# First MLP only for the chosen experts, through expert-sorted blocks of 256 rows

**Profiler page.** One profiled execution on the slowest core, in us unless ns is written; L12 is line 12 of the kernel. 1 busy time (PEld: TensorE's weight loads), 2 busy tenths in 40 slices (PEclk: granted clock), 3 DMA queues, 4 the chain that ended last, 5 costly groups with the idle time before them and its releaser, 6 DMA issues.

```text
span 919.3 us, 16609 instructions
## 1 busy us (share of the span) xinstructions
PE 816.2 (89%) x5448; PEld 633.8 (69%) x5448; DVE 564.8 (61%) x1107; ACT 399.4 (43%) x702; POOL 377.4 (41%) x312
## 2 busy tenths in 40 slices
PE   2889989889989889989889999788999984999996
PEld 1677835768744768754768753667888873888885
DVE  6678823467832486841576841549787696656755
ACT  3352275343266434257344257243534432533532
POOL 5433323333313253323253314213554435656756
PEclk9999999979999999999999999988999997999998
DMA  5301100101100011000000000040100001011110
GB/s 168 127 1 35 36 1 1 48 0 36 36 1 1 3 46 36 23 13 1 3 0 36 1 19 1 1 161 18 34 17 17 18 1 46 2 68 50 41 45 23
DMA packets 11704, 27.88 MB, mean 30 GB/s; under 512 B 1920, under 2 KB 4352, under 8 KB 11392
## 3 DMA queue, kind: packets, MB, share of 16 engines
q1 hardware_dynamic: 9344, 23.99, 7.4%
q0 software_dynamic: 576, 2.10, 0.7%
q10 hardware_dynamic: 1728, 0.98, 0.4%
HBM read 16.57 MB, written 2.10 MB: 20 GB/s over the span
## 4 chain that ended last, share of the span: by engine, by line
PE 69%; DVE 10%; issue 8%; ACT 6%; POOL 4%; DMA 1%; ACTq 1%; DVEq 0%; POOLq 0%; SPq 0%
PE PS L408 44%; PE PS L1332 4%; PE PS L1297 4%; ACT union L847 3%; PE PS L1432 3%; PE PS L1453 2%; PE PS L1322 2%; PE PS L1295 2%; PE PS L1309 2%; POOL hid_l L486 1%; PE PS L1282 1%; PE PS L614 1%; DVE oTs L1119 1%; DMA gb_s<-bias_f_dram 1%; DVE hid_t L480 1%
## 5 line engine op out<-in xcount | busy, mean ns | idle before, releaser
L486 POOL TENSOR_TENSOR hid_l<-hid_t,hid_h 128x512 fp32r<-128x512 f32 x96 | 132.3, 1380 | 283.2 <-ACT hid_h L473 282.9
L408 PE MATMUL PS<-xTh,Wh 128*128 128x512 f32 x384 | 166.9, 435 | 19.0 <-DVE hid_t L480 14.1
L408 PE MATMUL PS<-xTh,Wl 128*128 128x512 f32 x384 | 154.5, 402 | 0.0
L408 PE MATMUL PS<-xTl,Wh 128*128 128x512 f32 x384 | 154.1, 401 | 0.0
L473 ACT ACTIVATE hid_h<-hid_t 128x512 fp32r<-128x512 f32 x96 | 60.6, 631 | 178.0 <-DVE hid_t L480 141.8
L498 DVE SCALAR_TENSOR_TENSOR acc<-PS,comb,acc 128x256 f32<-128x256 f32 x256 | 108.8, 476 | 41.7 <-PE PS L408 38.1
L408 PE MATMUL PS<-Wh,hid_h 128*128 128x256 f32 x384 | 115.3, 300 | 11.1 <-POOL hid_l L486 11.1
L480 DVE TENSOR_TENSOR hid_t<-hid_t,PS 128x512 f32<-128x512 f32 x96 | 65.8, 686 | 81.4 <-PE PS L408 79.9
L467 ACT ACTIVATE hid_t<-PS 128x512 f32<-128x512 f32 x96 | 57.2, 595 | 133.4 <-PE PS L408 132.8
L408 PE MATMUL PS<-Wl,hid_h 128*128 128x256 f32 x384 | 109.7, 286 | 0.0
L408 PE MATMUL PS<-Wh,hid_l 128*128 128x256 f32 x384 | 109.3, 285 | 0.0
(11 more groups left out here) (225 smaller groups left out, 1617.7 us busy)
## 6 DMA issues: line engine op xcount, KB each, us to landing
wraw<-w_ffn_dram SPq DMA_DIRECT2D x9, 768.0 KB, 4.3
wraw<-w_moe_dram SPq DMA_DIRECT2D x8, 384.0 KB, 3.1
acc<-x_dram SPq DMA_DIRECT2D x4, 512.0 KB, 6.4
xc_h<-xTh SPq DMA_DIRECT2D x4, 512.0 KB, 3.2
xc_l<-xTl SPq DMA_DIRECT2D x4, 512.0 KB, 3.8
traw<-w_tern_dram SPq DMA_DIRECT2D x1, 2048.0 KB, 9.6
xd_h<-xTh SPq DMA_DIRECT2D x4, 512.0 KB, 3.2
xd_l<-xTl SPq DMA_DIRECT2D x4, 512.0 KB, 3.8
```

The source lines that it names most:

```text
L408: ins = eng.matmul(psum, lhs, rhs, start=first and n == 0, stop=last and n == 3 * len(pairs) - 1)
L486: eng.tensor_tensor(hid_l[n % 2][m][:, :], hid_t[h % 2][:, :], hid_h[n % 2][m][:, :].bitcast(F32), ALU.subtract).then_inc(s["lo_done"], 1)
```

**Timings so far.**

| what | value |
|---|---|
| median of three runs | 921.76 us |
| profiled execution: span | 919.3 us |
| TensorE (PE) busy | 816.2 us (89%) |
| VectorE (DVE) busy | 564.8 us (61%) |
| ScalarE (ACT) busy | 399.4 us (43%) |
| GpSimd (POOL) busy | 377.4 us (41%) |
| chain that ended last | PE 69%, DVE 10%, issue 8%, ACT 6%, POOL 4% |
| moved by DMA | 27.88 MB, mean 30 GB/s |

**Computes.**

```python
x = L0_attn_x                              # (4, 512, 256)
xn = _layernorm(x)
x = x + _L0_attn_ref(xn, ...) + _L0_ffn_ref(xn, ...)
xn = _layernorm(x)
x = x + _L1_attn_ref(xn, ...) + _L1_ffn_ref(xn, ...)

def _expert_ffn(x, w1, wg, w2):            # 256 -> 256 -> 256
    return jax.nn.silu(x @ w1) * (x @ wg) @ w2
def _L0_ffn_ref(x, W1, Wg, W2, Ws1, Wsg, Ws2, gate_w, gate_b, biases):
    output = _expert_ffn(x, Ws1, Wsg, Ws2)                    # shared expert
    gate_probas = jax.nn.softmax(x @ gate_w + gate_b, axis=-1)
    _, topk_idxs = jax.lax.top_k(gate_probas + biases, 3)     # 3 of 7 experts
    topk_probas = jnp.take_along_axis(gate_probas, topk_idxs, axis=-1)
    topk_probas = topk_probas / jnp.sum(topk_probas, axis=-1, keepdims=True)
    for e in range(7):
        w_e = jnp.sum(topk_probas * (topk_idxs == e), axis=-1)
        output = output + _expert_ffn(x, W1[e], Wg[e], W2[e]) * w_e[..., None]
    return output
```

**Modification.** The shared expert runs over all tokens in 8 blocks of 256, in the first body. Each token's three choices are given places in a list sorted by expert, each expert's part padded to whole blocks of 256 rows: 30 blocks at most (`ROUTED`). In the first body the routed weights are split once and written to DRAM (`w_split`), the list in DRAM (`x_sort`) is zeroed, and GpSimd writes the tokens' rows to their places by 48 indirect DMAs. The three other bodies run ten blocks each: SyncE loads a block's rows and its expert's split weights, TensorE transposes the rows, the block goes through gate, linear and back, VectorE copies the result out of PSUM, and SyncE writes it to `y_sort`. During the second MLP GpSimd gathers the results back by 48 indirect DMAs, and VectorE adds them to `acc` with their weights. In the second MLP itself the arithmetic is as before.

```diff
+BT = 256
+NRT, TOP = 7, 3
+SHARED = B * L // BT
+ROUTED = (B * L * TOP + NRT * (BT - 1)) // BT
+PER_BODY = ROUTED // (B - 1)
+assert PER_BODY * (B - 1) == ROUTED and PER_BODY % 2 == 0 and SHARED % 2 == 0
+UP, DN = 4 * HF, 2 * HF
...
-SLOTS = 50
-PLACES = dict(w1=0, w2=32, start=1, qkv=1, rope=4, split0=5, split1=3, qt=(2, 5, 7), p1=(1, 3, 5, 7, 9),
-              p0=0, negm=2, mt=(2, 4), av=1, ot=1, ao=2, wo=1)
...
+STEPS_FIRST, STEPS_REST = 3 * SHARED + 2, 3 * PER_BODY + 2
+PLACES_FIRST = dict(start=2, qkv=1, rope=4, split0=4, split1=2, qt=(5,), p1=range(3, 44, 6), negm=2, mt=(), av=0, ot=1,
+                    ao=0, wo=1)
+PLACES_REST = dict(start=2, qkv=1, rope=4, split0=4, split1=3, qt=(2, 6), p1=range(2, 44, 5), negm=2, mt=(4,), av=0,
+                   ot=1, ao=1, wo=1)
+SPLITS = {("split", 0): 0, ("qt", 0): 1, ("p1", 0): 2, ("p1", 11): 3, ("p1", 22): 4, ("p1", 33): 5, ("mt", 3): 6}
...
+        def pe_rows(eng, b, n):
+            r = PER_BODY * (b - 1) + n
+            eng.wait_ge(rows_in[n % 2], loads(b, n))
+            eng.wait_ge(FS["xt_done"], r + 1)
+            for k in range(DK):
+                for i in range(2):
+                    ins = eng.transpose(XTB[:, k * BT + i * P:k * BT + (i + 1) * P],
+                                        xs[n % 2][:, i * D + k * P:i * D + (k + 1) * P], idf[:, :])
+            ins.then_inc(FS["xt_full"], 1)
+        def pe_gate(eng, b, n):
+            u = ffn_unit(b, n)
+            if not isinstance(b, int):
+                eng.wait_ge(FS["xt_done"], PER_BODY * (b - 1) + n + 2)
+                eng.wait_ge(up_in[n % 2], loads(b, n))
+            elif n == 0:
+                eng.wait_ge(FS["split"], 1)
+            least(eng, FS["silu"], u)
+            pe_ffn_up(eng, b, n, 0, GB).then_inc(FS["g_full"], 1)
+        def pe_lin(eng, b, n):
+            least(eng, FS["t_done"], ffn_unit(b, n))
+            pe_ffn_up(eng, b, n, 1, UB).then_inc(FS["u_full"], 1)
+        def pe_ffn_up(eng, b, n, j, bank):
+            (wh, wl), (xh, xl) = ffn_up_view(b, n), ffn_x(b, n)
+            for m in range(2):
+                cols = slice(m * P, m * P + P)
+                ins = three(eng, bank[:, m * BT:(m + 1) * BT],
+                            [(wh[:, j, k, cols], wl[:, j, k, cols], xh[k], xl[k]) for k in range(DK)])
+            return ins
+        def pe_ffn_down(eng, b, n):
+            u = ffn_unit(b, n)
+            eng.wait_ge(FS["lo_done"], u + 1)
+            least(eng, FS["o_free"], u)
+            if not isinstance(b, int):
+                eng.wait_ge(dn_in[n % 2], loads(b, n))
+            wh, wl = ffn_dn_view(b, n)
+            for i in range(2):
+                tok = [slice(m * BT + i * P, m * BT + (i + 1) * P) for m in range(2)]
+                ins = three(eng, OB[:, i * D:(i + 1) * D],
+                            [(hid_h[n % 2][:, tok[m]], hid_l[n % 2][:, tok[m]], wh[:, m, :], wl[:, m, :])
+                             for m in range(2)])
+            ins.then_inc(FS["o_full"], 1)
...
+        def act_rows_hi(eng, b, n):
+            eng.wait_ge(FS["xt_full"], PER_BODY * (b - 1) + n + 1)
+            eng.wait_ge(FS["u_full"], ffn_unit(b, n) - 1)
+            eng.activation(xs_h[n % 2][:, :], XTB[:, :], ACT.Copy).then_inc(FS["xt_hi"], 1)
+        def dve_rows_lo(eng, b, n):
+            eng.wait_ge(FS["xt_hi"], PER_BODY * (b - 1) + n + 1)
+            eng.tensor_tensor(xs_l[n % 2][:, :], XTB[:, :], xs_h[n % 2][:, :].bitcast(F32), ALU.subtract)\
+               .then_inc(FS["xt_done"], 1)
...
+        def dve_ffn_out(eng, b, n):
+            eng.wait_ge(FS["o_full"], ffn_unit(b, n) + 1)
+            eng.wait_ge(y_out2[n % 2], loads(b, n))
+            eng.tensor_copy(ys[n % 2], OB[:, :]).then_inc(FS["o_free"], 1)
+        def dve_shared_add(eng, n):
+            eng.wait_ge(FS["o_full"], n + 1)
+            mine = acc[:, 2 * n:2 * n + 2, :]
+            eng.tensor_tensor(mine, mine, OB[:, :].rearrange("p (t d) -> p t d", d=D), ALU.add)\
+               .then_inc(FS["o_free"], 1)
...
+        def dve_gathered(eng, b, t):
+            eng.wait_ge(gath_in[t % GATHERS], 16 * (T // GATHERS * b + t // GATHERS + 1))
+            eng.wait_ge(XM["acc_done"], 16 * b + 2 * ((2 * t + 1) // 4) + 2 + 2)
+            w = wsel[:, bass.ds(b, 1), t:t + 1].rearrange("p o t -> p (o t)")
+            eng.scalar_tensor_tensor(out=acc[:, t, :], in0=gath[t % GATHERS], scalar=w, in1=acc[:, t, :],
+                                     op0=ALU.mult, op1=ALU.add).then_inc(FS["g_added"], 1)
+        def pool_gather(eng, b, t):
+            g = T * b + t
+            if g >= GATHERS:
+                eng.wait_ge(FS["g_added"], g - GATHERS + 1)
+            eng.indirect_dma_start(out=gath[t % GATHERS], out_offset=None, in_=y_sort,
+                                   in_offset=bass.IndirectOffsetOnAxis(ap=slot_i[:, b, t:t + 1], axis=0))\
+               .then_inc(gath_in[t % GATHERS], 16)
...
+        def bodies1(eng):
+            yield 0, BODY_FIRST
+            with eng.Fori(1, B) as b:
+                yield b, BODY_REST
...
+            link(eng.scalar_tensor_tensor(out=slot_of, in0=along(first_blk, [P, T, E]), scalar=float(BT),
+                                          in1=rank[:, 0:T, 0:E], op0=ALU.mult, op1=ALU.add))
+            for k in range(TOP):
+                link(eng.scalar_tensor_tensor(out=mine, in0=gsc[:, :, 0:E], scalar=float(k), in1=slot_of,
+                                              op0=ALU.is_equal, op1=ALU.mult))
+                link(eng.tensor_reduce(slot_f[:, k, :], mine, AX.X, ALU.add))
+            eng.tensor_copy(slot_i[:, :, :], slot_f[:, :, :]).then_inc(FS["slots_ready"], 1)
+            link(eng.tensor_tensor(last_blk, first_blk, n_blk, ALU.add))
+            link(eng.tensor_tensor(late_, across(jth, [P, ROUTED, E]), along(last_blk, [P, ROUTED, E]), ALU.is_ge))
+            link(eng.tensor_reduce(gsl[:, 0:ROUTED], late_, AX.X, ALU.add))
+            eng.tensor_scalar(blk_i, gsl[:, 0:ROUTED], float(E - 1), None, ALU.min)\
+               .then_inc(FS["blocks_ready"], 1)
+            for k in range(TOP):
+                link(eng.scalar_tensor_tensor(out=mine, in0=gsc[:, :, 0:E], scalar=float(k), in1=comb[0][:, :, 0:E],
+                                              op0=ALU.is_equal, op1=ALU.mult))
+                link(eng.tensor_reduce(wsel[:, k, :], mine, AX.X, ALU.add))
...
+        def act_ffn_weights(eng, e):
+            eng.wait_ge(FS["raw_in"], 16 * (e + 2))
+            if e >= 1:
+                eng.wait_ge(FS["w_out"], 32 * e)
+            q = 1 if e < 0 else 0
+            eng.activation(Wu[q][:, 0:UP], wraw[:, 0:UP], ACT.Copy)
+            eng.activation(Wd[q][:, 0:DN], wraw[:, UP:UP + DN], ACT.Copy).then_inc(FS["w_hi"], 1)
+        def ffn_weights_lo(eng, e):
+            q = 1 if e < 0 else 0
+            eng.wait_ge(FS["w_hi"], e + 2)
+            eng.tensor_tensor(Wu[q][:, UP:2 * UP], wraw[:, 0:UP], Wu[q][:, 0:UP].bitcast(F32), ALU.subtract)
+            eng.tensor_tensor(Wd[q][:, DN:2 * DN], wraw[:, UP:UP + DN], Wd[q][:, 0:DN].bitcast(F32), ALU.subtract)\
+               .then_inc(FS["split"], 1)
...
+            def load_raw(e):
+                sp.dma_start(wraw, w_ffn[e]).then_inc(FS["raw_in"], 16)
+            def store_weights(e):
+                sp.wait_ge(FS["split"], e + 2)
+                sp.dma_start(w_split[e, :, 0:2 * UP], Wu[0][:, :].bitcast(F32)).then_inc(FS["w_out"], 16)
+                sp.dma_start(w_split[e, :, 2 * UP:], Wd[0][:, :].bitcast(F32)).then_inc(FS["w_out"], 16)
...
+            def load_rows(r):
+                if r >= 2:
+                    sp.wait_ge(FS["xt_full"], r - 1)
+                sp.dma_start(xs[r % 2], x_sort[r * BT:(r + 1) * BT].rearrange("(p i) d -> p (i d)", i=2))\
+                  .then_inc(rows_in[r % 2], 16)
+            def load_up(r, e):
+                if r >= 1:
+                    sp.wait_ge(FS["u_full"], SHARED + r - 1)
+                sp.dma_start(Wu[r % 2][:, :].bitcast(F32),
+                             w_split[bass.ds(e, 1), :, 0:2 * UP].rearrange("o p c -> p (o c)")).then_inc(up_in[r % 2], 16)
+            def load_down(r, e):
+                if r >= 1:
+                    sp.wait_ge(FS["o_full"], SHARED + r - 1)
+                sp.dma_start(Wd[r % 2][:, :].bitcast(F32),
+                             w_split[bass.ds(e, 1), :, 2 * UP:].rearrange("o p c -> p (o c)")).then_inc(dn_in[r % 2], 16)
+            def store_out(r):
+                sp.wait_ge(FS["o_free"], SHARED + r + 1)
+                sp.dma_start(y_sort[r * BT:(r + 1) * BT].rearrange("(p i) d -> p (i d)", i=2), ys[r % 2])\
+                  .then_inc(y_out2[r % 2], 16)
+            load_raw(NRT)
             sp.wait_ge(tr_done, DK)
             load_columns((xc_h, xc_l), 0, xc_in)
-            sp.wait_ge(tr_done, 2 * B)
-            with sp.Fori(0, B - 1) as b:
-                load_expert(sp, 0, b, 1)
-                sp.wait_ge(a_full[0], RING1.full(b, ("qkv", NT - 1)))
```

(253 more changed lines are left out.)

327 lines of the change are left out of this document (176 added, 151 removed).

**Forecast.** The prediction took TensorE to bound the first layer's four bodies, with 69% of the chain that ended last. From 921.8 us it took 94 saved and added 43 given back: 871 us, between 835 and 905 in 8 cases of 10.

**Effect.** The kernel now needs 9.2% more time.

The changed kernel takes 1,007.1 us (median of four runs, 1,002.9 to 1,010.7) against 922.8 us before: 1.092 times as long, interval 1.087 to 1.096.

What follows compares the result with a forecast made beforehand.

Steps and rivals of the forecast that it cites:

- The pace and number of matmuls: First MLP: 768 wide and 768 narrow matmuls, 273 us, become 38 blocks of 36 narrow ones, 164 us; TensorE loses 94 us.
- All of it on the path as it stands: First layer's four bodies: TensorE bounds them, so all 94 us it loses come off the kernel's path before give-backs.
- 10 us for attention's own waits: First layer's bodies: with less MLP work to fill in, attention's waits on ScalarE and VectorE show, giving back 10 us.
- 8 us for the 48 gathered additions: Second MLP: 48 additions of about 0.48 us, 23 us on VectorE busy for 61% of the span, put 8 us on the path.
- 20 us for the blocks' transfers: Three bodies with routed blocks: 5 to 7 us of transfers per block against 4.7 us of TensorE lose 7 us each.
- 5 us for slots and splits in the first body: First body: assigning slots and splitting the weights give back 5 us.
- The way to the other side: GpSimd's 48 scatters and 48 gathers each hold its queue 1.38 us, TensorE waits: 132 us return, 960 us; slower 0.07.
- the 43 us that the main sum gives back: Whole kernel: the part of TensorE's 94 us saving lost again to transfers, attention's waits, slots and splits, and gathered additions.

**Why the prediction was wrong.**

It forecast 871 us, faster; the kernel took 1,007 us, 1.09 times as long. The main cause of the measured outcome: bringing the experts' results back by gathers lengthened the second MLP from 155.8 to 212.6 us, and with the gathers and their additions left out that stretch took 155.0 us; meanwhile the matmuls saved in the first layer returned nothing, since its four bodies went from 565.5 to 588.7 us. Another 7.8 us, for which the sum had no term, came at the end of the program.

- *The pace and number of matmuls.* Narrow matmuls at 0.12 us, 94 us less for TensorE: the pace held, twelve in 1.43 us. This step was sound.
- *"All of it on the path as it stands."* This step failed, and with it the 10 us for attention's own waits. When 91 us of the same matmuls were taken out of the kernel before, with nothing added, only 46 us came back; 45 us did not, where the sum had set 10 aside. TensorE's 69% of the chain did not mislead by being an average, for in the four bodies alone it is 70% (394 of 565 us). A chain tells what held the end, but not how closely the next engine follows. Within a body, the saving came mostly while row maxima are taken (41.1 to 32.8 us in the third body). The 38 us of exponentials did not move, nor did the 35 us before the maxima: there TensorE idled 8.5 us instead of 4.4, and its granted clock fell from 0.95 to 0.83.
- *8 us for the 48 gathered additions.* This term of the sum was mis-sized seven times over: 57 us. It priced the additions' work and not their place. GpSimd issued each gather in the very unit in which VectorE needed it, 2.8 us before it landed, and VectorE's next product waited behind. With each gather issued one unit earlier the stretch fell to 175.3 us and the kernel to 970.2 us: 37 us of waiting. The other 20 us remain with VectorE busy for 91% of that stretch and GpSimd's issues on the chain as well. The span's 61%, from which the 8 us were taken, is an average; in the second MLP VectorE was busy for 74% already before the change (115.9 of 155.8 us). The Trainium skill's page "DMA: Bandwidth & Descriptors", section "Anatomy of one DMA — SWDGE (gpsimd) path", puts a fixed cost of about 2.0 us, mostly completion, on a transfer that GpSimd issues. The trace has 2.8 us from issue to landing for 128 rows of 1 KB, which is that and somewhat more.
- *20 us for the blocks' transfers.* Right in size: with the weight traffic cut to slivers the last three bodies fell by 23.6 us in all. In the third, most of it was one load of a block's rows, which landed in 2.7 us with slivers and in 8.0 us behind whole weights.
- *5 us for slots and splits in the first body.* Mis-sized: that body should have lost 33 us of matmuls (a quarter of 273 us, against 35 for the eight shared blocks) and grew by 20. Two queues held it until the same moment, 127 to 130 us: the chain of loads, splits and stores of the experts' weights, some 13 us each, and 48 scatters on GpSimd, one every 1.27 us. Cutting either alone left it at 157 us of 160; cutting both gave 146.
- *The way to the other side.* GpSimd's holds by scatters and gathers were named, at 960 us, with TensorE waiting for the issues. The issues held GpSimd about as long as thought (1.27 us against 1.38), but scatters alone were not what held the first body, and in the second MLP it was mainly the landing that VectorE waited for. The 960 us left out the 43 us that the main sum gives back; with them this way would have come to about 1,003 us, close to what was measured, but by luck, since TensorE did not wait for the issues as it supposed.

Not accounted for: with weight traffic and two thirds of the scatters cut, the bodies still sum to 550 us, 31 more than the 519 of the kernel before with its matmuls cut. The trace of that run shows VectorE standing in order for the block's product (4.2 us in front of a copy out of PSUM in the third body) with attention's splits behind it, but no run isolates that, and the cause of these 31 us stays open.

**What to carry to other kernels.**

Before counting saved matmuls as saved time, cut the body into its stretches and ask in each which engine has no room; leaving out a third of the products of the old kernel measures what such a saving returns at the price of one run. A transfer that is issued in the same step that consumes it can put its latency into every step, as the gathers did here: on engines that run in order, issue it one unit earlier, and check that the engines that issue and consume it have room in that stretch. When one cause is cut and nothing moves, look whether the chain has passed to a second hold of the same length, and cut both.

**What the runs showed of the hardware.**

In these runs an indirect DMA of 128 rows of 1 KB was busy on GpSimd for 0.96 us, and back to back one started every 1.27 us, for scatters and gathers alike. The end of the program was longer with more of them, though no record of any engine's work fills the time: from the start of the last one-column matmuls to the end of the span it took 9.1 us with none, 13.3 with 48, 14.2 and 14.3 with 64, and 16.9 with 96, some 0.08 us for each (7.8 us / 96). TensorE's clock was low after it had idled: at the third body's start in the changed kernel it had stood still for 4.2 and 2.9 us between 327.2 and 335.5 us, and from 338.9 to 341.0 us its granted clock was 0.50. The 384-column projection matmuls started 0.32 us apart until 340.9 us and 0.17 us apart from 341.3 us on, which are the two levels of 1.2 and 2.4 GHz.
